# A fused scan-and-FFN kernel: two weight casts moved, one pair of transposes moved by a step, eight products split in half

### Which function is being tuned?

```
x: (16, 512, 256)
x = x + layernorm( scan(layernorm(x) @ B.T, decay A) @ W.T + b )
y = layernorm(x)
h = silu((y @ w1.T) * s1) * ((y @ w2.T) * s2)     # 256 -> 1024, ternary weights
h = gelu((h @ h1.T) * t1)                         # 1024 -> 1024
h = gelu((h @ h2.T) * t2)                         # 1024 -> 1024
x = x + layernorm((h @ w3.T) * s3)                # 1024 -> 256
```

### Which lines change?

The casts of chunks 4 and 5 (the first two of H1) leave their places behind up steps 2 and 3 and go ahead of step 0 and between silu and `hi` copy of step 1. `SECOND_HALF` goes from 5 to 6: the second half's transposes stand ahead of step 6, and `x_hi` and `x_lo` behind step 5's work instead of step 4's. Ahead of up step 8, TensorE computes the first half (256 positions) of the products of column blocks 0 and 3 for `k` = 0 and 1, which is 8 matmuls; the later `head_mixes` calls then compute only the other half of these.

```diff
+    EARLY_MIXES, EARLY_PARTS = (0, 3), 2
...
-        SECOND_HALF = 5
-        UP_CASTS = {2: (4,), 3: (5,), 11: (6,), 12: (7,), 13: (8,), 14: (9,), 15: (10, 11)}
+        SECOND_HALF = 6
+        UP_CASTS = {11: (6,), 12: (7,), 13: (8,), 14: (9,), 15: (10, 11)}
...
+                def early_mixes(t, k):
+                    pe.wait_ge(h0_split, up_no(t, k))
+                    if not exact:
+                        pe.wait_ge(w_cast, CASTS_UP + k + 1)
+                    for n in EARLY_MIXES:
+                        product(mix_bank(t, n)[:, 0:HL], H1 + k * HID + n * P, h_op[0], k, half_cols(0),
+                                k == 0, False)
...
                     for n in range(HEAD_MIXES):
-                        mm = mix_product(t, n, k)
+                        if n in EARLY_MIXES and k < EARLY_PARTS:
+                            mm = product(mix_bank(t, n)[:, HL:L], H1 + k * HID + n * P, h_op[0], k, half_cols(1),
+                                         False, False)
+                        else:
+                            mm = mix_product(t, n, k)
...
                     if i == SECOND_HALF:
                         turn(attn[1], normed, t0, 1, turn2_done, ln2_out)
+                    if i == KH:
+                        for k in range(EARLY_PARTS):
+                            early_mixes(t0, k)
                     up(t0, i)
...
                 def up(t, i):
                     silu(t, i)
+                    if t.par == 0 and i == 1 and not exact:
+                        cast_w(CASTS_UP + 1)
                     if i:
                         h0_hi_part(t, i - 1)
...
                 drive_copy()
                 if not exact:
+                    cast_w(CASTS_UP)
                     act.wait_ge(consts, 4)
```

### Where does the old version spend its time?

One profiled execution on the slowest core, in us unless ns is written; L12 is line 12 of the kernel. 1 busy time (PEld: TensorE's weight loads), 2 busy tenths in 40 slices (PEclk: granted clock), 3 DMA queues, 4 the chain that ended last, 5 costly groups with the idle time before them and its releaser, 6 DMA issues.

```text
span 189.7 us, 2718 instructions; the slowest of 8 cores (188.7 to 189.7 us)
## 1 busy us (share of the span) xinstructions
PE 178.8 (94%) x997; PEld 102.8 (54%) x997; DVE 129.7 (68%) x328; ACT 79.3 (42%) x130; POOL 26.5 (14%) x75
## 2 busy tenths in 40 slices
PE   7999978999999999999999999999999999999940
PEld 7877857565456744454446555544444444445830
DVE  2788789994399869848996445468899542332890
ACT  3246389767896511134537544621211211323100
POOL 2354440021000064400000000011300000000140
PEclk9999999999999999999999999999999999999995
DMA  5998999997000000000000000000000000000012
GB/s 153 254 314 253 250 323 299 349 345 294 2 3 0 0 0 2 3 0 0 0 0 3 0 0 0 0 3 28 28 28 29 0 3 0 0 0 0 5 60 60
DMA packets 3912, 14.67 MB, mean 77 GB/s; under 512 B 563, under 2 KB 1590, under 8 KB 2486
## 3 DMA queue, kind: packets, MB, share of 16 engines
q1 hardware_dynamic: 3888, 14.44, 24.3%
q10 hardware_dynamic: 6, 0.00, 0.0%
HBM read 13.39 MB, written 1.05 MB: 76 GB/s over the span
## 4 chain that ended last, share of the span: by engine, by line
PE 83%; DVE 10%; POOL 2%; issue 2%; ACT 1%; POOLq 0%; DVEq 0%
PE ffn L427 30%; PE ffn L428 30%; PE down L541 3%; DVE stats L782 2%; PE attn L427 2%; PE down L456 2%; PE down L428 2%; PE attn L428 2%; PE down L427 2%; DVE full L867 2%; PE attn L435 2%; PE down L531 2%; PE down L532 2%; POOL rstd L377 1%; DVE h_op L799 1%
## 5 line engine op out<-in xcount | busy, mean ns | idle before, releaser
L427 PE MATMUL ffn<-h_op,w_f 128*128 128x512 f16 x224 | 84.9, 379 | 0.0
L428 PE MATMUL ffn<-h_op,w_f 128*128 128x512 f16 x224 | 84.9, 379 | 0.0
L705 ACT ACTIVATE full<-ffn,mix_scale 128x512 f32<-128x512 f32 x28 | 19.2, 687 | 69.0 <-PE ffn L428 69.0
L895 DVE TENSOR_SCALAR h_op<-full 128x512 f16<-128x512 f32 x32 | 13.6, 424 | 34.0 <-ACT full L705 33.8
L428 PEld LDWEIGHTS ffn<-h_op,w_f 128*128 128x128 f16 x224 | 21.9, 98 | 26.1
L427 PEld LDWEIGHTS ffn<-h_op,w_f 128*128 128x128 f16 x224 | 21.9, 98 | 25.9
L799 DVE SCALAR_TENSOR_TENSOR h_op<-full,h_op 128x512 f16<-128x512 f32 (+1 forms) x56 | 34.3, 613 | 1.3
L427 PE MATMUL ffn<-x_op,w_f 128*128 128x256 f16 (+1 forms) x96 | 26.5, 308 | 0.6 <-DVE x_op L799 0.6
L428 PE MATMUL ffn<-x_op,w_f 128*128 128x256 f16 (+1 forms) x96 | 26.5, 308 | 0.0
L374 POOL TENSOR_TENSOR var_plus<-mean_var,eps 128x1 f32<-128x1 f32 x26 | 5.5, 213 | 149.2 <-DVE mean_var L784 149.0
L867 DVE SCALAR_TENSOR_TENSOR full<-ffn,gate_scale,full 128x256 f32<-128x256 f32 (+1 forms) x24 | 13.7, 572 | 10.6 <-ACT full L681 10.4
(11 more groups left out here) (106 smaller groups left out, 199.7 us busy)
## 6 DMA issues: line engine op xcount, KB each, us to landing
w_f<-w_dram SPq DMA_DIRECT2D x5, 1024.0 KB, 32.6
h_op<-w_dram SPq DMA_DIRECT2D x4, 1024.0 KB, 13.3
w_spare<-w_dram SPq DMA_DIRECT2D x2, 1024.0 KB, 23.6
x_io<-x_dram SPq DMA_DIRECT2D x4, 256.0 KB, 4.7
out_dram<-x_io SPq DMA_DIRECT2D x8, 128.0 KB, 1.9
bw_sb<-bw_dram SPq DMA_DIRECT2D x2, 256.0 KB, 5.6
rows_sb<-rows_dram SPq DMA_DIRECT2D x1, 256.0 KB, 17.4
cols_sb<-cols_dram SPq DMA_DIRECT2D x1, 17.0 KB, 6.3
```

Source lines behind the costliest of these rows:

```text
L427: pe.matmul(bank, w, hi(op)[:, k, cols], start=start, stop=False)
L428: return pe.matmul(bank, w, lo(op)[:, k, cols], start=False, stop=stop)
L705: act.activation(full[n % UNIT_BUFS][:, :], mix_bank(t, n)[:, :], ACT.Gelu, scale=mix_scale[:, layer, c:c + 1]).then_inc(gelu_done, 1)
L895: dve.tensor_scalar(hi(op)[part], full[n % UNIT_BUFS][:, :], 2.0 ** power, None, ALU.mult).then_inc(g_hi, 1)
```

### What were the times without the change?

| | |
|---|---|
| median of 3 executions | 192.66 us (192.54 to 224.82) |
| profiled execution: its own time | 191.61 us |
| profiled execution: span | 189.7 us (core 0; all cores 188.7 to 189.7) |
| TensorE matmul busy, whole span | 178.8 us (94%) |
| TensorE busy, 20 to 25 / 25 to 30 / 30 to 34 us | 4.57 / 3.68 / 3.91 us |
| TensorE busy, 34 to 50 / 50 to 100 / 100 to 177 us | 16.00 / 50.00 / 77.00 us |
| ScalarE busy, 20 to 25 / 25 to 30 us | 1.86 / 5.00 us |
| ScalarE idle before the silu of step 0 (at 21.18 us), and before the `hi` copy of step 0 (at 23.43 us) | 1.63 us, 0.97 us |
| weight pieces staged in h_op (pieces 0 to 3, issued 3.54 to 6.3 us): issue to landing, least / median / most | 8.9 / 13.3 / 19.5 us |
| granted TensorE clock, 20 to 177 us | 1.00 |

### What was expected?

TensorE was taken to set the time, without idle time from 34 to 177 us. Early products 0.87 us, plus 0.26, less 0.03 for step 8, gave 1.1 us: 192.66 to 191.6 us, 8 times in 10 between 191.0 and 192.4 us.

### What happened to the run time?

Change in run time: -0.63%.

The changed kernel took 191.47 us (median of 8, 190.89 to 192.18) against 192.6 us before, measured beside it. The ratio is 0.9937 with a 95% interval of 0.9913 to 0.9961, so it is faster by some 1.2 us. 191.6 us was forecast.

A forecast was written before the change was run, and what follows sets the result against it.

The forecast's parts named there:

- The early products sit in the hole ahead of step 8: On TensorE ahead of up step 8: the eight early products, 0.87 us, sit in the hole and leave head_mixes.
- Step 8 stays where it is: Step 8 stays near 29.85 us: VectorE loses 0.71 us of idle time but has one more step ahead of x_lo.
- the small balance: Net shift of the start of up step 8 on TensorE, forecast as 0.03 us lost.
- Step 5 fills the first hole: On TensorE ahead of the transposes: step 5's 8 matmuls, 0.87 us, fill the 0.98 us hole.
- The wait of 0.26 us ahead of the first wide product goes: On TensorE at 33.58 us: the wait for the lo split of step 8, about 0.26 us, goes.
- The casts fit in their new places: On ScalarE: the casts, 1.04 us each, meet idle times of 1.63 and 0.97 us; piece 2 lands at about 19.8 us.
- the feared late piece: Piece 2 lands some 2.5 us later on the slowest core; the cast ahead of step 0 holds every silu: about 193.8 us.
- The sum: Total gain on TensorE: 0.87 us from early products, plus 0.26 us, less 0.03 us for step 8, is 1.1 us.
- the last term: The 0.03 us taken off the total gain for the start of up step 8 on TensorE.

### Why was the prediction right?

**The main cause.** TensorE sets the time here, and in the first tile's up stage it had three holes: 0.98 and 0.15 us ahead of the second half's transposes, about 0.77 us ahead of step 8, and 0.26 us ahead of the first wide product, that is the first product of 512 positions, behind step 11. The change puts work that had to be done anyway into the first two, and moves two casts so that the wait ahead of step 8 ends earlier. The stage, from up step 0 to the first product of the next layer's own stage, went from 30.85 to 29.62 us, 1.23 us less, and the kernel from 192.6 to 191.47 us, ratio 0.9937 (0.9913 to 0.9961). Nothing took it back later: TensorE is busy without a gap from 34 to 177 us in both profiles.

**The early products sit in the hole ahead of step 8 (0.87 us in the forecast).** Right. With these eight half-width products taken out of the changed kernel, step 8 starts at the same 9.65 us after step 0, TensorE's wait ahead of it grows from 0.36 to 1.23 us, and the stage is 30.47 us, 0.85 us longer.

**Step 8 stays where it is, as the idle time that VectorE no longer has pays for one more step ahead of `x_lo`, the second half's split.** Right in mechanism, but the small balance had the wrong sign: step 8 was forecast 0.03 us later and came 0.13 us earlier. Counted from step 0, VectorE's gating (gate product) of step 4 started 0.80 us earlier, where 0.71 us of idle time was expected to go, and the extra step pushed the split back by 0.69 us where 0.74 us was forecast. The casts are what made this so: with the two casts put back, VectorE waits 0.71 us for the silu of step 4 again, step 8 starts at 10.46 instead of 9.65 us, the stage is 30.42 us and the ratio to the kernel before 0.9978 (0.9950 to 1.0007).

**Step 5 fills the first hole, and the sum has no term of its own for that.** Right to within 0.2 us, and the runs show why. The later transposes and split alone, without the rest of the change, made the stage longer: 31.27 against 30.85 us. Put back to the old place in the changed kernel, with casts and products as changed, they cost 0.2 us of stage (29.82 against 29.62 us). The forecast missed that step 5 waits 0.32 us for VectorE's gating of step 1, because that wait had been hidden behind the transposes. It cost nothing, as TensorE still had 0.36 us to wait for the split ahead of step 8.

**The wait of 0.26 us ahead of the first wide product goes, because VectorE is one step further on behind the later split.** It went: 0.11 us from start to start there, against 0.37 us before. The later transposes and split are enough for that, with nothing else changed, but they are not needed: with the casts and the early products alone the start to start is 0.11 us too. With only the casts it was 0.29 us and with only the products 0.27 us, so 0.18 and 0.16 us of the wait stayed.

**The casts fit in their new places.** Right. ScalarE still idles 0.64 us between the first cast and the silu of step 0 on the slowest core. On four other cores that cast waited for the transfer of its piece, longest on core 3:

```profile
20.64 1.06 ACT L658 ACTIVATE w_f<-h_op 128x1024 f16<-128x1024 f32 x1 [1.06 <-DMA h_op<-w_dram]
21.60 0.89 ACT L698 ACTIVATE full<-ffn,silu_scale 128x256 f32<-128x256 f32 x2
```

So the feared late piece did come, and there the cast left ScalarE no idle time ahead of the silu of step 0. Yet the stage on core 3 is 29.62 us like the others, since VectorE gated step 0 only at 22.94 us, 2.87 us after the start of step 0, as before the change. A piece later by the 2.5 us that the forecast feared was not seen.

**The sum** was 0.87 + 0.26 - 0.03 = 1.1 us; the trace says 0.85, 0.25 and 0.13, together 1.23 us. The miss is in the last term.

**The parts don't add one by one.** The casts alone take 0.85 us off the stage (30.00 us) and the early products alone also 0.85 us (30.00 us), yet both together only 1.03 us (29.82 us). Each fills or removes much the same hole, the one ahead of step 8; what the second one still adds is the 0.18 us that the casts alone had left ahead of the first wide product. The later transposes open a larger hole ahead of step 8 (2.04 us when alone), and it is this hole that the other two parts close; only so does filling the first one count.

### What carries over to other kernels?

Before a hole is filled by moving work into it, follow what the moved work released: here the later transposes and split, alone, opened 0.4 us more ahead of step 8 than step 5 had filled (stage 31.27 instead of 30.85 us), and the gain came only with other work to put there and with the casts out of the way of the engine that feeds the split. Try parts alone and taken off: two parts that each gain 0.85 us may gain 1.03 us together, when they draw on the same hole. Where the start of a kernel scatters between cores, as here by 2.8 us in one execution, measure a change of one microsecond from an event just ahead of it to one just behind it.

### What did the runs show of the hardware?

**Behind a hole of 2.04 us the clock fell, on two cores of eight.** With the later transposes alone, in the one execution taken, all eight cores had that hole. On six the clock stayed at 1.00; on cores 2 and 5 it was 0.50 afterwards, that is 1.2 of 2.4 GHz. Half-width matmuls then started 0.21 instead of 0.11 us apart, on core 2 from the end of the hole at 30.7 us to 34 us, and on core 5 only from 31.6 us, after 1.2 us of matmuls at the full rate, to 34.8 us. The stage took 32.9 instead of 31.27 us, 1.6 us more than on the other cores with the same hole. Ahead of the hole those two had been granted 1.00 like the others. In the profiled executions of the kernels with holes of up to 1.24 us the clock did not fall there. Executions without a profile give only the mean clock of a core: in 3 of 22 of the kernel before, the slowest core spanned 191.3 to 191.7 us at a mean of 0.979 to 0.981, like core 2 here (191.7 us, 0.981). Whether its smaller holes cost the clock there is not shown, nor what decides between two cores with the same hole. The Trainium skill, "TensorE: Matmul & The Clock Gate", section "What's actually happening", says that the rate which the clock gate grants takes two levels only, half and full; the windows of 0.50 and 1.00 agree, and 0.98 in the window from 34 to 36 us of core 2 contains the end of the half rate.

**The bracket understates a hole.** Ahead of step 8 before the change the bracket said 0.61 us. The products alone, 8 x 0.109 = 0.87 us, pushed step 8 by only 0.11 us (9.78 to 9.89 us after step 0), so they found 0.76 us. The rows agree: a row's idle time is counted from the modelled end of the last matmul, 0.27 us after its start, while matmuls that don't wait start 0.11 us apart, so 0.16 us is to be added to 0.61. What a hole holds is read from start to start.

**All eight cores ran dense at full clock.** From 50 to 177 us every core had TensorE busy for 127.00 of 127 us at a granted clock of 1.00, in the changed kernel, and the rate agrees: full-width matmuls 0.215 us apart. The Trainium skill, "TensorE: Matmul & The Clock Gate", section "Seeing it yourself", states that once three cores of a die run dense matmuls a current limit takes the die to 13/16 of the clock. In this profiled execution it did not, with four such cores on each die, and for it the measurement decides; that it never happens with this kernel is not shown.
